# An autoencoder layer: one load of x and one store of y split into five transfers each

### What does this kernel compute?

```python
h = sigmoid(x @ w + b)        # x: 512 x 10202, w: 10202 x 32, b: 32, float32
y = sigmoid(h @ w.T)          # y: 512 x 10202
```

### What was edited?

The second half's second load of x (tiles 40 to 79) is issued as five loads of 8 tiles each, 128 rows of 8 KB, all adding to the same semaphore; TensorE waits for all five. The first block of y (128 batch rows of the first half) is stored as five strips of 2,048 columns (the last 2,010), each issued once ScalarE has finished that strip. The other loads and stores are as before.

```diff
+LAST_LOADS = [1, 5]
-PIECES = [[[(0, STRIPS)], [(0, STRIPS)]], [[(0, 2), (2, STRIPS)], [(0, STRIPS)]]]
+PIECES = [[[(j, j + 1) for j in range(STRIPS)], [(0, STRIPS)]], [[(0, 2), (2, STRIPS)], [(0, STRIPS)]]]
...
                     if half > 0:
                         sp.wait_ge(x_used, (half - 1) * CHUNKS + c + 1)
-                    begin, end = CUTS[c] * HB, CUTS[c + 1] * HB
-                    sp.dma_start(x_sb[:, begin:end], x[half, :, begin:end]).then_inc(x_loaded[c], 16)
+                    loads = LAST_LOADS[half] if c == CHUNKS - 1 else 1
+                    wide = (CUTS[c + 1] - CUTS[c]) * HB // loads
+                    for begin in range(CUTS[c] * HB, CUTS[c + 1] * HB, wide):
+                        sp.dma_start(x_sb[:, begin:begin + wide],
+                                     x[half, :, begin:begin + wide]).then_inc(x_loaded[c], 16)
...
                 for c in range(CHUNKS):
-                    pe.wait_ge(x_loaded[c], half * 16 + 16)
+                    pe.wait_ge(x_loaded[c], half * (16 * (LAST_LOADS[1] if c == CHUNKS - 1 else 1)) + 16)
```

### Where does the old version spend its time?

The page is one execution under the profiler, slowest core; times in us unless marked ns, Lnnn a source line. Parts: engine busy times, 40 slices in busy tenths (PEclk is TensorE's granted clock), DMA queues, the critical chain, the costliest instruction groups (busy, mean ns, idle before and its releaser), DMA issues.

```text
span 106.5 us, 1163 instructions
## 1 busy us (share of the span) xinstructions
PE 61.7 (58%) x504; PEld 27.4 (26%) x504; DVE 3.9 (4%) x5; ACT 39.3 (37%) x44; POOL 2.1 (2%) x11
## 2 busy tenths in 40 slices
PE   0069001996009959999999997799999600000000
PEld 0069000442004523333334563333333100000000
DVE  0007400000000010000000001000000000000000
ACT  4000000000000017999999100599999950000000
POOL 5200000000000000000000000000000000000000
PEclk9999965559985999999999999999999955555555
DMA  3999969996999799988959899998989999989960
GB/s 62 419 504 492 477 262 492 492 492 262 468 492 492 338 400 492 492 369 369 483 245 475 368 399 490 445 445 353 475 356 434 466 425 422 548 368 399 475 276 15
DMA packets 1442, 43.21 MB, mean 406 GB/s; under 512 B 160, under 2 KB 160, under 8 KB 160
## 3 DMA queue, kind: packets, MB, share of 16 engines
q1 hardware_dynamic: 1440, 43.18, 95.7%
HBM read 22.28 MB, written 20.89 MB: 405 GB/s over the span
## 4 chain that ended last, share of the span: by engine, by line
PE 31%; DMA 28%; ACT 18%; ACTq 1%; DVE 1%; SPq 1%; issue 1%
DMA x_sb<-x 28%; ACT x_sb L183 16%; PE logits_ps L153 16%; PE logits_ps L136 14%; PE logits_ps L143 1%; ACT y_sb L183 1%; ACT h_sb L178 1%; ACTq L34 1%; DVE partial_sb L168 1%; SPq L89 0%; SPq L83 0%; ACTq L177 0%
## 5 line engine op out<-in xcount | busy, mean ns | idle before, releaser
L153 PE MATMUL logits_ps<-wT_sb,h_sb 32*128 32x512 f32 x160 | 33.9, 634 | 1.5 <-ACT h_sb L178 1.2
L136 PE MATMUL logits_ps<-x_sb,wb_sb 128*32 128x256 f32 x320 | 22.0, 442 | 13.6 <-DMA x_sb<-x 13.6
L183 ACT ACTIVATE x_sb<-logits_ps 128x1024 f32<-128x1024 f32 x20 | 18.4, 1133 | 1.2 <-PE logits_ps L153 1.2
L183 ACT ACTIVATE y_sb<-logits_ps 128x1024 f32<-128x1024 f32 x20 | 18.4, 1133 | 1.2 <-PE logits_ps L153 1.2
L136 PEld LDWEIGHTS logits_ps<-x_sb,wb_sb 128*32 128x32 f32 x320 | 11.2, 127 | 24.6 <-DMA x_sb<-x 14.4
L153 PEld LDWEIGHTS logits_ps<-wT_sb,h_sb 32*128 32x128 f32 x160 | 11.5, 183 | 23.1 <-ACT x_sb L183 10.3
L178 ACT ACTIVATE h_sb<-logits_ps,wb_sb 128x256 f32<-128x256 f32 x2 | 0.9, 473 | 42.8 <-PE logits_ps L143 42.8
L124 PE MATMUL logits_ps<-ident,wb_sb 128*128 128x128 f32 x20 | 4.4, 419 | 6.3 <-DMA wb_sb<-wb 6.3
L124 PEld LDWEIGHTS logits_ps<-ident,wb_sb 128*128 128x128 f32 x20 | 4.1, 227 | 6.3 <-issue 6.3
L163 DVE COPY wT_sb<-logits_ps 128x1024 f32<-128x1024 f32 (+1 forms) x3 | 3.0, 1043 | 8.8 <-PE logits_ps L124 8.8
L168 DVE COPY partial_sb<-logits_ps 128x256 f32<-128x256 f32 x2 | 0.8, 424 | 53.2 <-PE logits_ps L136 53.2
(11 more groups left out here) (1 smaller groups left out, 0.1 us busy)
## 6 DMA issues: line engine op xcount, KB each, us to landing
x_sb<-x SPq DMA_DIRECT2D x4, 5120.0 KB, 19.1
y<-y_sb SPq DMA_DIRECT2D x2, 5101.0 KB, 21.5
y<-x_sb SPq DMA_DIRECT2D x1, 5101.0 KB, 19.3
y<-x_sb SPq DMA_DIRECT2D x1, 3053.0 KB, 16.5
y<-x_sb SPq DMA_DIRECT2D x1, 2048.0 KB, 14.7
wb_sb<-wb SPq DMA_DIRECT2D x1, 1280.5 KB, 5.4
```

The source lines that it names most:

```text
L136: step = nc.tensor.matmul(partial_ps[g * D:(g + 1) * D, :], wb_sb[:, t * D:(t + 1) * D], x_sb[:, t * HB:(t + 1) * HB], start=t < GROUPS, s ...
L153: step = nc.tensor.matmul(logits_ps[:, n % PAIR_BUFFERS, i, :], h_sb[rows, b * P:(b + 1) * P], wT_sb[rows, j * BANK:(j + 1) * BANK], start ...
L183: nc.scalar.activation(y_home[half][:, b, m * PAIR * BANK:(m + 1) * PAIR * BANK], logits_ps[:, n % PAIR_BUFFERS, :, :], ACT.Sigmoid).then_ ...
```

### How fast was the old version?

| | before |
|---|---|
| time, median of 3 (lowest to highest) | 107.93 us (107.63 to 107.96) |
| profiled execution: its own time | 108.28 us |
| profiled execution: its span | 106.5 us |
| TensorE matmul busy | 61.7 us, 58% |
| ScalarE busy | 39.3 us, 37% |
| transfers | 43.21 MB, mean 406 GB/s, main queue 95.7% of 16 engines |
| loads of x issued at | 1.2 us, then two of the second half at 25.8 and 37.6 us |
| stores of the first half issued at | 49.9 and 59.1 us |
| stores of the second half issued at | 72.1, 77.6 and 86.8 us |

### What did the forecast say?

The prediction took transfers to bound the kernel where the change acts: 107.9 us, less 0.8 at the turn, plus 0.2 for more rows and completions, gave 107.3 us, 8 times in 10 between 106.2 and 108.6 us.

### Faster or slower?

About level: a run takes 0.46% more time than it did.

| | before | after |
|---|---|---|
| time, median of 13 (lowest to highest) | 107.96 us (107.52 to 108.54) | 108.49 us (108.17 to 108.75) |
| profiled execution: its own time | 108.28 us | 108.27 us |
| profiled execution: its span | 106.5 us | 106.5 us |
| ratio after / before | | 1.0046, 95% interval 1.0026 to 1.0066 |

A forecast was written before the change was run, and what follows sets the result against it.

The forecast's parts named there:

- The loss at the turn, 0.8 us to be won back.: Between the second load of x and the first store: about 1.0 us lost per engine, 0.8 us won back by 8 KB rows.
- Starting them early brings nothing by itself.: Strips of y, ready from about 42 us, stand behind the second load of x until about 55 us: no gain.
- The cost of more rows, 0.2 us.: On the transfer queue: 64 more rows per engine, under about 5 ns each, plus eight completions add 0.2 us.
- The 442 GB/s: Rate of the store with 16 KB rows, no worse than 40 KB rows, taken to show a small fixed row cost.
- A backlog that carries any gain or loss to the end.: Last three stores: landings at 428 to 437 GB/s, so the queue never runs dry and passes mid-kernel changes to the end.
- The way to the other side: Short rows: 15 ns for each of an engine's 80, 1.2 us, stall unchanged, giving 109.1 us; slower by over 0.3%: 0.22.

### Why was the prediction wrong?

The main cause of the measured loss, 0.5 us, is that the stores of the first block are now issued as each strip is ready, from 43.8 us on, while the last load of x still runs. With everything of the change kept but the five stores issued together when the block is ready, at 50.1 us, the kernel took 108.10 us where the change took 108.59 us beside it and the kernel before 107.88 us. Two more pairs with the same rows issued early and late differ by 0.40 and 0.56 us. That the early issue costs is shown by these times. That the cost falls on the load ahead of the waiting stores is only pointed at, by longer packets of that load in one trace of each kernel, and why it should is open.

Two steps of the prediction failed, the gain of 0.8 us at the turn and the early issue put at nothing.

- **The loss at the turn, 0.8 us to be won back.** This is the larger miss. The rows that start near 53 us took 2.5 us each instead of 1.51, and this was put down to the turn from reading x to writing y and to the size of the rows there. It wasn't won: after the change the stretch from 52.5 to 55.0 us moved 292 GB/s, before 278 GB/s, and with the early issue taken away the kernel was still 0.22 us slower than before, not 0.6 us faster. With 40 KB rows at the turn and the small rows elsewhere a row took 2.2 us; with an earlier load of x split in 20, the same turn passed at the full rate, 1.52 us a row; with the first block's store in 20 pieces, issued together, rows took 2.1 us at 44 us, before any store was issued. The turn and the size of its rows aren't what sets it. The prediction also read one execution as the kernel's usual course. That one was 0.3 us slower than the median, and its long packets lost 1.25 us on average, where the other kernels that issue no store early lost 0.08 to 0.85 us. What causes the slow stretch stays open.
- **"Starting them early brings nothing by itself."** The reasoning was that the queue is served in order and full until 55 us, so that a store which stands in it early changes nothing. The stores indeed gained nothing. But it left out that the issue could cost, and it costs 0.38 us (0.14 us as two standard errors) over three pairs.
- **The cost of more rows, 0.2 us.** The mechanism was right, and so was the bound: a row costs a little under 5 ns. With 64 rows and eight completions on each engine that is 0.35 us by the starts of the rows, where the sum had 0.2. (The 442 GB/s that it was read from counts rows where they start; by its landings that store moved 431 GB/s.) In the time it was 0.22 us by medians with the strips issued late, 0.08 us with the five small loads alone and 0.10 us with the five late strips alone.
- **A backlog that carries any gain or loss to the end.** The queue was full to the end in after as in before. But the end is that of the last of 16 engines, not of the average one. Splitting the first block's store in 20 and issuing the pieces together made the average engine 1.03 us later than in before and the last one 0.07 us. With an earlier load split in 20 the average was 0.35 us later and the last 0.32 us earlier. So a cost on all engines need not move the time of the kernel, as long as the one furthest behind is spared a part of it.
- **The way to the other side** was sought in a fixed cost of 15 ns for a small row. The kernel did become slower, but mostly through the issue; the row costs a third of that.

Together: 0.2 to 0.35 us for the rows and about 0.4 us for the early issue, with nothing seen to be won at the turn, against a measured 0.5 us with an interval of 0.3 to 0.7 us. That 108.49 us lies within the range given, 106.2 to 108.6 us, is no merit of the reasoning: its sum pointed the other way.

### What carries over to other kernels?

When one queue is full, splitting a store so that its parts can be issued sooner doesn't make them leave sooner, and the earlier issue itself can cost: here 0.4 us in 108. Where a store is split at all, test the split and the earlier issue apart; the wait for the whole block costs one line. And where the executions of a kernel differ by 1 us, a loss of that size read from one trace isn't yet a loss that the kernel always has, nor does its place say what causes it: look at the same stretch in a second kernel before counting on it. Last, take the cost of a row from the distance between starts or landings, since the lengths of the records overlap, and look at when each engine is done, since the last one sets the time.

### What did the runs show of the hardware?

- On one engine the starts of rows in the same transfer follow each other by 80 ns for 2,048 bytes, 306 for 8,192, 607 for 16,384, 904 for 24,424 and 1,511 for 40,960. All lie within 1.5 ns of 27.2 bytes for each ns plus 4.8 ns for each row, loads and stores alike.
- A slow stretch stood within the last load of x in nine of the ten changed kernels' profiled executions (counting the change's two), and in before. Its packets took 0.7 to 1.3 us more, on the average of the 16 engines, than at the full rate. It stood near 53 us in most, near 44 us with the first block's store in 20 pieces issued late, at both with only the store in strips issued early, and was absent (0.08 us) with one earlier load in 20. That last kernel also had the narrowest times, 108.02 to 108.22 us in 12 runs, where before had 107.37 to 108.56 us in 35. The engines were busy throughout near 53 us; near 44 us they had stood idle for 0.28 to 0.39 us on average just before. Its cause stays open.
- The queue named "instruction" on the page moves two packets of 16 KB in each execution. In before they took 0.98 us at 26.7 us and 1.04 us at 51.0 us, each on one transfer engine. The engine that had the first one also had a row of 40 KB take 2.02 us right after instead of 1.51 us, and it finished its last row at 105.7 us, where the median engine was done at 103.5 us. The end of the kernel is that engine's. In all eleven traces the last engine was done 1.1 to 2.9 us behind the median one; every transfer has eight rows on each engine, so an engine that lags is given no less to do.
